# Attention values as narrow stationary operands in four column tiles, with the softmax sum as a second product

## The chip, the cores and the metric

One Trainium2 chip, and one of its cores. The metric is the device time of one execution in microseconds. The kernel before has a median of 1224.37 us over three runs (1224.03 to 1227.32).

## What is computed

Three blocks follow each other on an activation of 64 batches x 64 positions x 128 channels: a delta-rule attention, a gated product with eight experts (xattn), and a transformer layer (ffn). Each is followed by a layer norm. The change is in the third block's attention:

```
qkv = layer_norm(x) @ w_qkv + b_qkv          # q, k, v: 16 heads of 8 channels
scores = einsum('bqhd,bkhd->bhqk', q, k) / sqrt(8)
probs = softmax(scores, axis=-1)
ctx = einsum('bhqk,bkhd->bqhd', probs, v).reshape(B, T, D)
h = x + ctx @ w_o + b_o
# then layer_norm(h), top-2 routing over 8 experts, and the mixture of experts
```

## The kernel before, in words

The program is a chain of stages, one block of code for each engine in each stage. `attend_stage` does layer norm, attention, output projection, second layer norm and routing. The expert stage (`moe_stage`) begins when it is done.

The stage works on G = 8 groups of GB = 8 batches. A group is NU = 4 units of UB = 2 batches. For a unit n, TensorE (PE) makes the scores two units ahead (`scores`, L1526: 4 matmuls of 256 columns), VectorE (DVE) takes the row maximum and subtracts it (`shift`, L1792, L1794), ScalarE (ACT) exponentiates (L1686), PE turns the probabilities (`turn_probs`, L1536), ACT copies them to SBUF as `pT` (L1681), and PE mixes the values (`mix_values`, L1545). Every engine's order is written out by hand in its function `group`, with semaphores between them.

All of this is in float32. The profile records a float32 matmul as two weight loads and two matmuls, and a transpose as one of each.

In `mix_values` the stationary operand is a 128x128 block of `pT` (keys on rows, queries of two heads on columns) and the moving one 36 columns of `vx`: the values of two heads and a column of ones, for two pairs of heads. The result has queries on partitions, with the softmax sum in each ninth column. One unit is two halves b = 0, 1 of 4 matmuls each. They share one PSUM bank `ps_c`, so the mixing of unit n waits until unit n - 1 is read (`c_ready`):

```
last = nc.tensor.matmul(mix[:, b * 2 + rp, :, hp, :, :]...,
                        pT[b][:, rp * 2 + hp, :],
                        vx[j][:, (u * UB + b) * 2 + rp, :, hp, :, :]..., start=True, stop=True)
```

`divide` on DVE (L1805, L1810) takes the reciprocal of the sums (two instructions of 64 partitions, 16 elements each) and multiplies (two of 64 x 128) into `cx`. A group later, in unit u = 2, PE turns `cx` with four transposes (`turn_mix`, L1558), ACT copies the result out with the bias of the values in four instructions (`read_mix`, L1694, into `cT`), and PE multiplies by `w_o` in eight matmuls (`make_output`, L1566), two for each pair of batches, as even and odd heads lie in separate halves. DVE then adds the residual and starts the second layer norm (`residual`, L1819, L813 to L821), POOL takes the root (L827), and DVE normalises in unit u = 3 (`normalise_h`, L834 for `hh`). PE turns `hh` (`turn_h`, L1573) and makes the routing logits (`route`, L1579). `make_q`, `make_k` and `make_v` (L1503, L1507, L1517) of the next group stand between these, and all of them share the bank `ps_m`.

Of the kernel before, what the change touches and what calls it, by code (L numbers as in the profile page):

```python
# [35 lines left out]
P = 128  # L36
# [1228 lines left out]
def attend_stage(nc, a, w, scr, sem):  # L1265
# [17 lines left out]
     scored, maxed, shifted, exped, p_turned, p_copied, mixed, inverted, c_ready, c_turned, c_copied, o_proj,  # L1283
     x2_biased, h_ready, summed, hh_ready, hh_turned, h2_ready, routed, logits_ready, const, mask_made, w1_high, w1_split, numbered, chosen, counted,
     placed, slotted, addressed, recounted, emptied) = (
# [3 lines left out]
             "inverted", "c_ready", "c_turned", "c_copied", "o_proj", "x2_biased", "h_ready", "summed", "hh_ready",  # L1289
             "hh_turned", "h2_ready", "routed", "logits_ready", "const", "mask_made", "w1_high", "w1_split", "numbered",  # L1290
             "chosen", "counted", "placed", "slotted", "addressed", "recounted", "emptied"))
    dealt = w["dealt"]
    cols = w["cols"]
    with ExitStack() as ctx:
# [16 lines left out]
        xh = mem("xh", [P, TILES, D])  # L1311
# [14 lines left out]
        h2T = mem("h2T", [P, GT])  # L1326
# [17 lines left out]
        mix = ps_c[:, 0:UB * 16 * (HD + 1)].rearrange("p (n x y h d) -> p n x y h d", x=2, y=2, h=2, d=HD + 1)  # L1344
        mix_slots = ps_c[:, 0:UB * 16 * (HD + 1)].rearrange("p (n h d) -> p n h d", h=2, d=HD + 1)
# [7 lines left out]
        def _(sp):  # L1353
            sp.dma_start(wqkv[:].rearrange("p a d -> p (a d)"), a["L0_ffn_w_qkv"]).then_inc(weights_in, 16)
            for half in range(2):
                for b2 in range(2):
                    src = dram_ap(a["L0_ffn_w_o"], half * HD * D, [[2 * HD * D, H // 2], [D, HD], [1, D]])
                    sp.dma_start(wo[b2 * 64:(b2 + 1) * 64, half, :], src).then_inc(weights_in, 16)
                    src = dram_ap(a["L0_ffn_b_qkv"], 2 * D + half * HD, [[2 * HD, H // 2], [1, HD], [1, 1]])
                    sp.dma_start(bv[b2 * 64:(b2 + 1) * 64, half:half + 1], src).then_inc(weights_in, 16)  # L1360
# [11 lines left out]
        def _(pool):  # L1372
            for t in (*vx, *kx, cT):
                nc.gpsimd.memset(t[:], 0.0).then_inc(const, 1)
            pool.wait_ge(const, 5)
            for j in range(2):
                for half in range(2):
                    nc.gpsimd.memset(vx[j][half * S:(half + 1) * S, :, half, :, :, HD:HD + 1], 1.0).then_inc(const, 1)
            pool.wait_ge(const, 9)
            pool.wait_ge(weights_in, NW * 16)  # L1380
# [106 lines left out]
        def _(pe):  # L1487
# [103 lines left out]
            def group(g, j):  # L1591
                ahead, behind = not final(g), not first(g)
                for u in range(NU):
# [24 lines left out]
                    if u == 2 and behind:  # L1618
                        turn_mix(g - 1, 1 - j, ahead)
# [619 lines left out]
```

## Time and profile before

| | us |
|---|---|
| median of three runs | 1224.37 |
| the profiled execution, its own time | 1212.73 |
| its span | 1211.0 |
| PE busy over the span | 836.0 |
| DVE busy | 817.8 |
| ACT busy | 497.4 |
| POOL busy | 564.8 |

The profiled execution is 11.64 us below the median of the other runs. Changes are therefore summed against it and carried over to the median. Start times are counted from the span's start. The attention stage lies between about 655 and 1000 us, its loop over the groups between about 693 and 955 us. PE and PEld are two rows of one engine: matmuls, and weight loads that overlap them. A time in square brackets behind a row is idle time of that engine just before it, with the instruction that ended it.

### The profile page before, as it was taken

The numbers are of one execution on the slowest core, as the hardware profiler recorded it, in microseconds if no ns is written. First come the engines' busy times: TensorE is split into PE (matmuls) and PEld (weight loads), VectorE is DVE, ScalarE is ACT, GpSimd is POOL, SyncE is SP. The second block draws the span as 40 slices with busy tenths as digits, with TensorE's granted clock in tenths as the row PEclk, the third lists the DMA queues.
The fourth block names the chain that finished last, engine by engine and source line by source line (L and its number), as shares of the span: only waits on it lengthen the run. The fifth ranks groups of instructions, "written<-read, shape, count | busy, mean of one in ns | idle before, by whom it ended". The sixth has DMA issues, their size and how long they took to land. (4 is left out here: it accounts for less than half of the span.)

```text
span 1211.0 us, 16390 instructions
## 1 busy us (share of the span) xinstructions
PE 836.0 (69%) x4314; PEld 668.3 (55%) x4314; DVE 817.8 (68%) x2185; ACT 497.4 (41%) x932; POOL 564.8 (47%) x674
## 2 busy tenths in 40 slices
PE   3754905656677749989993698889887615999900
PEld 2324902333335628767771487777776614999900
DVE  1893829999993657888884476776786414555556
ACT  1873404544442334444441354445443103666600
POOL 1000316666662448778775133333444461666621
PEclk9875556787877569999996698999888656999965
DMA  4535993756701153334401300000000012222142
GB/s 113 197 126 77 352 346 98 207 145 196 211 13 36 35 114 95 70 70 97 101 11 36 117 1 1 8 12 19 19 19 18 19 36 56 73 81 76 54 124 84
DMA packets 83946, 107.89 MB, mean 89 GB/s; under 512 B 18656, under 2 KB 51347, under 8 KB 81696
## 3 DMA queue, kind: packets, MB, share of 16 engines
q1 hardware_dynamic: 65312, 77.80, 23.9%
q0 software_dynamic: 6992, 26.92, 5.8%
q10 hardware_dynamic: 11568, 2.31, 1.5%
q8 instruction: 31, 0.51, 0.2%
q14 instruction: 43, 0.35, 0.1%
HBM read 73.67 MB, written 34.24 MB: 89 GB/s over the span
## 5 line engine op out<-in xcount | busy, mean ns | idle before, releaser
L1239 POOL TENSOR_TENSOR xa_hid_lo<-xa_hid,xa_hid_hi 128x512 fp32r<-128x512 f32 x96 | 134.6, 1418 | 51.7 <-ACT xa_hid_hi L1169 51.5
L1169 ACT ACTIVATE xa_hid_hi<-xa_hid 128x512 fp32r<-128x512 f32 x128 | 79.9, 632 | 117.2 <-DVE xa_hid L1206 116.9
L710 POOL TENSOR_TENSOR qs<-state,qrep 128x512 f32<-128x512 f32 x64 | 80.8, 1272 | 65.8 <-PE ps_o L764 41.4
L1206 DVE SCALAR_TENSOR_TENSOR xa_hid<-xa_ps_h,xa_gates 128x512 f32<-128x512 f32 x128 | 85.3, 685 | 36.7 <-PE xa_ps_h L1114 28.4
L775 PE MATMUL ps_g<-wsel,esel 128*16 128x512 f32 x64 | 42.9, 760 | 96.2 <-POOL wsel L718 96.2
L2033 POOL DMA_INDIRECT mixed_scr<-mo_y,mo_where x78 | 77.0, 987 | 42.2 <-POOL mo_where L2030 30.3
L1545 PEld LDWEIGHTS at_ps_c<-at_vx,at_pT 128*128 128x128 f32 x512 | 69.6, 212 | 26.2 <-DVE at_cx L1810 21.1
L764 PE MATMUL ps_o<-qs,ident 128*128 128x256 f32 x256 | 83.7, 484 | 0.0
L764 PEld LDWEIGHTS ps_o<-qs,ident 128*128 128x128 f32 x256 | 58.8, 241 | 44.9 <-issue 33.6
L1545 PE MATMUL at_ps_c<-at_vx,at_pT 128*128 128x36 f32 x512 | 71.6, 293 | 14.6 <-DVE at_cx L1810 13.9
L668 ACT ACTIVATE state<-ps_state 128x256 f32<-128x256 f32 x128 | 42.2, 381 | 92.1 <-DVE ps_work L734 88.8
L2111 ACT ACTIVATE mo_gel<-mo_ps_h,mo_b 128x256 f32<-128x256 f32 x156 | 61.5, 475 | 39.2 <-PE mo_ps_h L2065 39.2
L2074 PE MATMUL mo_ps_y<-bT,mo_gel 128*128 x624 | 75.9, 275 | 0.0
L1526 PE MATMUL at_ps_s<-at_kx,at_qx 128*128 128x256 f32 x256 | 74.1, 442 | 0.4 <-DVE at_prob L1794 0.4
L2074 PEld LDWEIGHTS mo_ps_y<-bT,mo_gel 128*128 128x128 f32 x624 | 73.0, 192 | 0.0
L1681 ACT ACTIVATE at_pT<-at_ps_p 128x512 f32<-128x512 f32 x64 | 34.7, 594 | 80.0 <-PE at_ps_p L1536 80.0
L775 PEld LDWEIGHTS ps_g<-wsel,esel 128*16 128x16 f32 x64 | 3.8, 99 | 112.9 <-POOL wsel L718 74.4
L827 POOL TENSOR_TENSOR at_ln_rstd<-at_ln_var,halfpow 128x4 f32<-128x4 f32 x8 | 8.4, 1044 | 122.1 <-DVE at_ln_var L821 122.1
L1792 DVE TENSOR_REDUCE at_top<-at_ps_s 128x16 f32<-128x1024 f32 x32 | 39.2, 1224 | 37.0 <-PE at_ps_s L1526 36.4
L1112 PE MATMUL xa_ps_o<-xa_hid_hi,xa_pout 128*128 128x512 f32 x128 | 52.4, 410 | 14.3 <-DVE xa_hid_lo L1211 12.5
L1112 PE MATMUL xa_ps_h<-xa_x_hi,xa_pin 128*128 128x512 f32 x128 | 51.9, 405 | 12.3 <-DVE xa_hid L1206 8.7
L1526 PEld LDWEIGHTS at_ps_s<-at_kx,at_qx 128*128 128x128 f32 x256 | 55.0, 226 | 8.9 <-DVE at_prob L1794 0.8
(279 smaller groups left out, 2414.0 us busy)
## 6 DMA issues: line engine op xcount, KB each, us to landing
slots_scr<-empty_rows POOLq DMA_DIRECT2D x17, 1056.0 KB, 5.7
krep<-k_scr SPq DMA_DIRECT2D x64, 256.0 KB, 4.7
qrep<-q_scr SPq DMA_DIRECT2D x64, 256.0 KB, 6.9
xa_gates<-gate_scr SPq DMA_DIRECT2D x8, 2048.0 KB, 14.8
mo_rows<-slots_scr SPq DMA_DIRECT2D x39, 132.0 KB, 2.3
mo_mixed<-mixed_scr SPq DMA_DIRECT2D x8, 512.0 KB, 4.1
xs<-in_x_dram SPq DMA_DIRECT2D x8, 256.0 KB, 3.2
k_scr<-kT SPq DMA_DIRECT2D x8, 256.0 KB, 10.6
```

What stands on the lines that cost most here:

```text
L710: nc.gpsimd.tensor_tensor(qs[hc % 2][:, :, t % HC, :], kept[t % 2][:], qrep[c % 2][:, :, t % CH, :], ALU.mult).then_inc(qs_made, 1)
L764: last = nc.tensor.matmul(ps_o[hc % 2][:, 0:HC * B], w["ident"][:], qs[hc % 2][:, i, :, :].rearrange("p t b -> p (t b)"), start=(i == 0), ...
L775: nc.tensor.matmul(ps_g[:], esel[:, e, :, :].rearrange("p b e -> p (b e)"), wsel[e % 2][:], start=(e == 0), stop=(e == XE - 1)).then_inc(g ...
L1112: nc.tensor.matmul(out, w_hi[:, m, :], o_hi, start=start, stop=False)
L1169: nc.scalar.activation(hid_hi[m % NS][:], hid[m % NB][:], ACT.Identity).then_inc(high, 1)
L1206: nc.vector.scalar_tensor_tensor(out=hid[m % NB][:], in0=ps_h[m % NB][:], scalar=0.0, in1=gates[j][:, m // XC, :], op0=ALU.max, op1=ALU.mu ...
L1239: nc.gpsimd.tensor_tensor(hid_lo[m % NS][:], hid[m % NB][:], hid_hi[m % NS][:].bitcast(F32), ALU.subtract).then_inc(low_pool, 1)
L1526: last = nc.tensor.matmul(ps_s[u % 2][:, b * 2 + hp, :, :].rearrange("p r s -> p (r s)"), qx[j][:, u * UB + b, 2 * hp:2 * hp + 2, :].rearr ...
L1545: last = nc.tensor.matmul(mix[:, b * 2 + rp, :, hp, :, :].rearrange("p x h d -> p x (h d)"), pT[b][:, rp * 2 + hp, :], vx[j][:, (u * UB + ...
L2033: nc.gpsimd.indirect_dma_start(out=scr["mixed_scr"][:, :], out_offset=bass.IndirectOffsetOnAxis(ap=where[j % YR][:, n:n + 1], axis=0), in_ ...
L2074: last = nc.tensor.matmul(ps_y[j % 2][:, n * P:(n + 1) * P], gel[j % 2][:, c, n * P:(n + 1) * P], w["w2"][:, bass.ds((e * FC + c) * D, D)] ...
L2111: nc.scalar.activation(gel[j % 2][:, c, :], ps_h[c][:, 0:BS], ACT.Gelu_apprx_tanh, bias=b1[:, bass.ds(expert * FC + c, 1)]).then_inc(gelue ...
```

## The change

`mix_values` swaps the operands. The stationary one is now `vx`, 128 rows and 32 columns for each head of a set of four: eight of its columns hold values, at a place given by the row of heads (rp) and by which half of the partitions the keys lie in, and the rest is zero. The moving one is 64 columns of `pT`. The output of head h4 lies on partitions 32*h4 to 32*h4 + 31, and two matmuls (rp = 0, 1) add up in it. The softmax sums come from a second set of the same matmuls with `one_each`, a constant of ones and zeros, as stationary operand. A half now has 16 matmuls of 32 x 64 where it had 4 of 128 x 36.

The result has channels on partitions. `turn_mix` and `read_mix` are gone, `divide` is one reciprocal of 128 x 128 and one multiplication of 128 x 128 that writes `cT`, and `make_output` has 4 matmuls where it had 8 and stands where `turn_mix` stood. The bias of the values is multiplied by `w_o` once at the start and added to `bo`. `read_v` is four ACT instructions of 64 x 128 where it was two of 64 x 256. `xh` and `h2T` have one buffer where they had two.

The core of the diff:

```
-        wo, = mem("wo", [P, 2, D], 1)
+        wo, = mem("wo", [P, D], 1)
-        bv, = mem("bv", [P, 2], 1)
+        bv, = mem("bv", [P, 1], 1)
+        one_each, = mem("one_each", [P, 2, 32], 1)
-        xh = mem("xh", [P, TILES, D])
+        xh = mem("xh", [P, TILES, D], 1) * 2
-        vx = mem("vx", [P, GB * 2, 2, 2, 2, HD + 1])
+        vx = mem("vx", [P, GB * 2, RG, 32])
+        bv_wide = pT[0][:, 0, :]
-        rden = mem("rden", [P, UB * 8])
-        cx = mem("cx", [P, GB * 8, HD])
-        cT, = mem("cT", [P, NPR, 2, 2, S], 1)
+        rden = mem("rden", [P, UB, S])
+        cT = mem("cT", [P, GB, S])
+        mix, weight = (ps_c[:, i * UB * S:(i + 1) * UB * S].rearrange("p (b s) -> p b s", b=UB) for i in range(2))
...
             def mix_values(n, j, u, b):
+                if b == 0 and n == 0:
+                    pe.wait_ge(bias_wide, 3)
                 pe.wait_ge(p_copied, n * UB + (b + 3))
-                for rp in range(2):
-                    for hp in range(2):
-                        last = nc.tensor.matmul(mix[:, b * 2 + rp, :, hp, :, :].rearrange("p x h d -> p x (h d)"),
-                                                pT[b][:, rp * 2 + hp, :],
-                                                vx[j][:, (u * UB + b) * 2 + rp, :, hp, :, :].rearrange(
-                                                    "p x h d -> p x (h d)"), start=True, stop=True)
+                for out in (mix, weight):
+                    for rp in range(2):
+                        for h4 in range(RG):
+                            hp, h2 = h4 // 2, h4 % 2
+                            by = one_each[:, rp, :] if out is weight else vx[j][:, (u * UB + b) * 2 + rp, h4, :]
+                            last = nc.tensor.matmul(out[32 * h4:32 * h4 + 32, b, :], by,
+                                                    pT[b][:, rp * 2 + hp, h2 * S:(h2 + 1) * S], start=(rp == 0), stop=(rp == 1))
                 last.then_inc(mixed, 1)
 
-            def turn_mix(x, j, after_v):
+            def make_output(x, j, after_v):
                 pe.wait_ge(c_ready, x * NU + NU)
...
                 for p in range(NPR):
-                    last = nc.tensor.transpose(tiles_m[:, p, :], cx[j][:, p * 16:p * 16 + 16, :].rearrange("p n d -> p (n d)"),
-                                               w["ident"][:])
-                last.then_inc(c_turned, 1)
...
+                    last = nc.tensor.matmul(tiles_m[:, p, :], cT[j][:, 2 * p:2 * p + 2, :].rearrange("p b s -> p (b s)"),
+                                            wo[:], start=True, stop=True)
                 last.then_inc(o_proj, 1)
...
                     if u == 2 and behind:
-                        turn_mix(g - 1, 1 - j, ahead)
+                        make_output(g - 1, 1 - j, ahead)
...
-                    if u == 2 and behind:
-                        make_output(g - 1)
...
+            pe.wait_ge(bias_wide, 1)
+            nc.tensor.matmul(ps_c[:, 0:D], bv_wide, wo[:], start=True, stop=True).then_inc(bias_wide, 1)
...
+                    for rp in range(2):
+                        at = rp * 16 + r2 * HD
+                        last = nc.scalar.activation(dst[:, half * TILES:(half + 1) * TILES, rp, :, at:at + HD],
+                                                    src[:, :, rp * 2 + r2, :, :], ACT.Identity)
...
-                for half in range(2):
-                    rows = slice(half * S, (half + 1) * S)
-                    last = nc.vector.reciprocal(rden[u % 2][rows, :], mix_slots[rows, :, half, HD])
-                last.then_inc(inverted, 1)
+                nc.vector.reciprocal(rden[u % 2][:], weight).then_inc(inverted, 1)
                 dve.wait_ge(inverted, n + 1)
...
+                if u == 0 and n >= 2 * NU:
+                    dve.wait_ge(o_proj, n // NU - 1)
+                nc.vector.tensor_tensor(cT[j][:, u * UB:(u + 1) * UB, :], mix, rden[u % 2][:], ALU.mult).then_inc(c_ready, 1)
...
+            nc.vector.tensor_copy(bv_wide, bv[:].to_broadcast([P, P])).then_inc(bias_wide, 1)
             normalise_x(0, 0)
+            dve.wait_ge(bias_wide, 2)
+            nc.vector.tensor_tensor(bo[:], bo[:], ps_c[:, 0:D], ALU.add).then_inc(bias_wide, 1)
```

The order of PE's matmuls in the units u = 2 and u = 3 of a group before, from the last `make_v` on (`at_cx` is the mixed result, `at_ps_m` the shared bank):

```order
L1517 MATMUL at_ps_m<-at_wqkv,at_h1T 128x128 x4
L1545 MATMUL at_ps_c<-at_vx,at_pT 128x2x18 x4
L1558 MATMUL at_ps_m<-ident,at_cx 128x128 x4
L1545 MATMUL at_ps_c<-at_vx,at_pT 128x2x18 x4
L1566 MATMUL at_ps_m<-at_wo,at_cT 128x128 x8
L1526 MATMUL at_ps_s<-at_kx,at_qx 128x256 x4
L1536 MATMUL at_ps_p<-ident,at_prob 128x128 x8
```

The same place in the changed kernel:

```order
L1518 MATMUL at_ps_m<-at_wqkv,at_h1T 128x128 x4
L1551 MATMUL at_ps_c<-at_pT,at_vx 32x64 x8
L1551 MATMUL at_ps_c<-at_pT,at_one_each 32x64 x8
L1562 MATMUL at_ps_m<-at_wo,at_cT 128x128 x4
L1551 MATMUL at_ps_c<-at_pT,at_vx 32x64 x8
L1551 MATMUL at_ps_c<-at_pT,at_one_each 32x64 x8
L1527 MATMUL at_ps_s<-at_kx,at_qx 128x256 x4
L1537 MATMUL at_ps_p<-ident,at_prob 128x128 x8
```

The output projection now stands ahead of the second half of the mixing, and no transposes stand before it.

ACT's order at the same place before, in units u = 2 and u = 3 (`at_cT` is written by `read_mix`, `at_vx` by `read_v`):

```order
L1681 ACTIVATE at_pT<-at_ps_p 128x512 x2
L1676 ACTIVATE at_vx<-at_ps_m 64x8x4x8 x2
L1694 ACTIVATE at_cT<-at_ps_m,at_bv 64x4x64 x4
L1686 ACTIVATE at_prob<-at_prob 128x1024
L1681 ACTIVATE at_pT<-at_ps_p 128x512 x2
```

And in the changed kernel:

```order
L1679 ACTIVATE at_pT<-at_ps_p 128x512 x2
L1673 ACTIVATE at_vx<-at_ps_m 64x4x4x8 x4
L1684 ACTIVATE at_prob<-at_prob 128x1024
L1679 ACTIVATE at_pT<-at_ps_p 128x512 x2
```

The four instructions of `read_mix` are gone from between the values and the exponential, and the values take four instructions where they took two.

## Rows read from the trace of the kernel before

**Rows 1.** Windows of two groups: busy us (count) of each engine, clock, DMA share, GB/s

```profile
822.45:856.59 34.14, 30.07 (x190) 26.60 (x189) 24.86 (x65) 16.11 (x27) 14.59 (x23) 0.90 0.05 17
856.59:890.72 34.13, 30.06 (x189) 26.52 (x189) 24.84 (x65) 16.11 (x27) 14.59 (x23) 0.90 0.05 17
```

**Rows 2.** Timeline of PE through one group: start us, us, instruction, [idle before]

```profile
794.54 1.04 PE L1536 MATMUL at_ps_p<-ident,at_prob 128*128 128x128 f32 x8
795.42 1.02 PE L1507 MATMUL at_ps_m<-at_h1T,at_wqkv 128*128 128x512 f32 x2
797.42 1.97 PE L1545 MATMUL at_ps_c<-at_vx,at_pT 128*128 128x36 f32 x16 [0.98 <-DVE at_cx L1810]
...
805.51 0.98 PE L1545 MATMUL at_ps_c<-at_vx,at_pT 128*128 128x36 f32 x8
807.43 2.05 PE L1566 MATMUL at_ps_m<-at_wo,at_cT 128*128 128x128 f32 x16 [0.95 <-ACT at_cT L1694]
809.32 1.89 PE L1526 MATMUL at_ps_s<-at_kx,at_qx 128*128 128x256 f32 x8
811.05 1.04 PE L1536 MATMUL at_ps_p<-ident,at_prob 128*128 128x128 f32 x8
813.04 1.08 PE L1545 MATMUL at_ps_c<-at_vx,at_pT 128*128 128x36 f32 x8 [0.95 <-DVE at_cx L1810]
815.29 0.84 PE L1573 MATMUL at_ps_m<-ident,at_hh 128*128 128x128 f32 x4 [1.17 <-DVE at_hh L834]
815.93 1.76 PE L1545 MATMUL at_ps_c<-at_vx,at_pT 128*128 128x36 f32 x8
817.49 1.85 PE L1579 MATMUL at_ps_m<-at_wg,at_h2T 128*128 128x8 f32 x8
819.20 3.57 PE L1526 MATMUL at_ps_s<-at_kx,at_qx 128*128 128x256 f32 x8
```

**Rows 3.** Weight loads of the mixing and of make_v in the same group

```profile
797.42 1.86 PEld L1545 LDWEIGHTS at_ps_c<-at_vx,at_pT 128*128 128x128 f32 x16 [1.81 <-DVE at_cx L1810]
...
802.78 0.97 PEld L1517 LDWEIGHTS at_ps_m<-at_wqkv,at_h1T 128*128 128x128 f32 x8
```

**Rows 4.** Groups by line: busy us, mean ns | idle before, and its releasers

```profile
L1545 PE MATMUL at_ps_c<-at_vx,at_pT 128*128 128x36 f32 x512 | 71.6, 293 | 14.6 <-DVE at_cx L1810 13.9 <-ACT at_pT L1681 0.7
L1566 PE MATMUL at_ps_m<-at_wo,at_cT 128*128 128x128 f32 x128 | 20.9, 330 | 7.7 <-ACT at_cT L1694 7.7
L1573 PE MATMUL at_ps_m<-ident,at_hh 128*128 128x128 f32 x32 | 7.1, 360 | 14.5 <-DVE at_hh L834 14.5
```

**Rows 5.** Windows around a fall of the clock, columns as in rows 1

```profile
812.20:815.60 3.40, 1.39 (x11) 1.28 (x12) 3.23 (x8) 0.57 (x2) 3.09 (x7) 1.00 0.00 0
815.60:819.00 3.40, 3.40 (x20) 3.40 (x18) 3.33 (x8) 1.83 (x2) 2.40 (x4) 0.50 0.06 20
...
822.40:849.70 27.30, 23.23 (x165) 20.39 (x164) 20.71 (x56) 14.07 (x24) 9.58 (x17) 1.00 0.04 11
```

**Rows 6.** Timeline of DVE in units u = 2 and u = 3

```profile
809.62 0.69 DVE L1819 TENSOR_TENSOR at_h<-at_xb,at_ps_m 128x512 f32<-128x512 f32 x1 [4.27 <-PE at_ps_m L1566]
...
811.67 0.17 DVE L821 TENSOR_SCALAR at_ln_var<-at_ln_mean 128x4 f32<-128x4 f32 x1
...
811.85 0.51 DVE L1805 RECIPROCAL at_rden<-at_ps_c 64x16 f32<-64x16 f32 x2
812.40 0.59 DVE L1810 TENSOR_TENSOR at_cx<-at_ps_c,at_rden 64x128 f32<-64x128 f32 x2
813.08 2.16 DVE L834 TENSOR_SCALAR at_hh<-at_h,at_ln_mean,at_ln_rstd 128x128 f32<-128x128 f32 x4
```

**Rows 7.** Group of another stage's reciprocal, columns as in rows 4

```profile
L557 DVE RECIPROCAL sc_norm<-sc_norm 128x128 f32<-128x128 f32 x8 | 7.6, 953 | 0.3
```

**Rows 8.** Timeline of the stage's end: the last turn, copy and output

```profile
956.10 1.09 PE L1558 MATMUL at_ps_m<-ident,at_cx 128*128 128x128 f32 x4 [0.38 <-ACT at_logits L1705]
...
958.96 3.68 PE L1566 MATMUL at_ps_m<-at_wo,at_cT 128*128 128x128 f32 x16 [1.76 <-ACT at_cT L1694]
...
968.58 1.11 PE L1573 MATMUL at_ps_m<-ident,at_hh 128*128 128x128 f32 x4 [5.58 <-DVE at_hh L834]
```

**Rows 9.** Timeline of the stage's beginning

```profile
668.12 1.09 PE L1498 MATMUL at_ps_m<-ident,at_xh 128*128 128x128 f32 x4 [19.23 <-DVE at_xh L1776]
```

More of the change, by code:

```diff
@@ L1325, in attend_stage @@
         hx = mem("hx", [P, TILES, XCOLS])
-        h2T = mem("h2T", [P, GT])
+        h2T = mem("h2T", [P, GT], 1) * 2
         logits = mem("logits", [P, TILES, NE])
@@ L1354, in _ @@
             sp.dma_start(wqkv[:].rearrange("p a d -> p (a d)"), a["L0_ffn_w_qkv"]).then_inc(weights_in, 16)
-            for half in range(2):
[L1356 to L1360, printed above, removed]
+            for h4 in range(RG):
+                rows = slice(32 * h4, 32 * h4 + 32)
+                src = dram_ap(a["L0_ffn_w_o"], h4 * HD * D, [[RG * HD * D, RG], [D, HD], [1, D]])
+                sp.dma_start(wo[rows, :], src).then_inc(weights_in, 16)
+                src = dram_ap(a["L0_ffn_b_qkv"], 2 * D + h4 * HD, [[RG * HD, RG], [1, HD], [1, 1]])
+                sp.dma_start(bv[rows, :], src).then_inc(weights_in, 16)
             sp.dma_start(wg[:], a["L0_ffn_w_gate"]).then_inc(weights_in, 16)
@@ L1372, in _ @@
         def _(pool):
-            for t in (*vx, *kx, cT):
+            for t in (*vx, *kx, one_each):
                 nc.gpsimd.memset(t[:], 0.0).then_inc(const, 1)
@@ L1557, in turn_mix @@
                 for p in range(NPR):
-                    last = nc.tensor.transpose(tiles_m[:, p, :], cx[j][:, p * 16:p * 16 + 16, :].rearrange("p n d -> p (n d)"),
-                                               w["ident"][:])
-                last.then_inc(c_turned, 1)
-            def make_output(x):
-                pe.wait_ge(c_copied, x + 1)
-                for p in range(NPR):
-                    for half in range(2):
-                        last = nc.tensor.matmul(tiles_m[:, p, :], cT[:, p, half, :, :].rearrange("p b s -> p (b s)"),
-                                                wo[:, half, :], start=(half == 0), stop=(half == 1))
+                    last = nc.tensor.matmul(tiles_m[:, p, :], cT[j][:, 2 * p:2 * p + 2, :].rearrange("p b s -> p (b s)"),
+                                            wo[:], start=True, stop=True)
                 last.then_inc(o_proj, 1)
@@ L1673, in read_v @@
                     rows = slice(r2 * S, (r2 + 1) * S)
-                    src = ps_m[rows, :].rearrange("p (n x y d) -> p n x y d", x=2, y=4, d=HD)[:, :, r2, :, :]
-                    dst = vx[j][rows, half * GB:(half + 1) * GB, r2, :, :, 0:HD].rearrange("p n y h d -> p n (y h) d")
-                    last = nc.scalar.activation(dst, src, ACT.Identity)
+                    src = tiles_m[rows].rearrange("p b (r2 h d) -> p b r2 h d", h=RG, d=HD)
+                    dst = vx[j][rows].rearrange("p (b r1) h c -> p b r1 h c", r1=2)
+                    for rp in range(2):
+                        at = rp * 16 + r2 * HD
+                        last = nc.scalar.activation(dst[:, half * TILES:(half + 1) * TILES, rp, :, at:at + HD],
+                                                    src[:, :, rp * 2 + r2, :, :], ACT.Identity)
                 last.then_inc(v_read, 1)
@@ L1686, in exp @@
                 nc.scalar.activation(pv, pv, ACT.Exp).then_inc(exped, 1)
-            def read_mix(x):
-                act.wait_ge(c_turned, x + 1)
-                src = ps_m[:].rearrange("p (n h s) -> p n h s", n=NPR, h=2)
-                for b2 in range(2):
-                    rows = slice(b2 * 64, (b2 + 1) * 64)
-                    for half in range(2):
-                        last = nc.scalar.activation(cT[rows, :, half, b2, :], src[rows, :, half, :], ACT.Identity,
-                                                    bias=bv[rows, half:half + 1])
-                last.then_inc(c_copied, 1)
             def read_h2(x, j):
@@ L1719, in group @@
                         read_v(g + 1, 1 - j, 1)
-                    if u == 2 and behind:
-                        read_mix(g - 1)
                     if u == 3 and behind:
@@ L1802, in divide @@
                     read_ranks(ranks, j)
-                for half in range(2):
-                    rows = slice(half * S, (half + 1) * S)
-                    last = nc.vector.reciprocal(rden[u % 2][rows, :], mix_slots[rows, :, half, HD])
-                last.then_inc(inverted, 1)
+                nc.vector.reciprocal(rden[u % 2][:], weight).then_inc(inverted, 1)
                 dve.wait_ge(inverted, n + 1)
-                for half in range(2):
-                    rows = slice(half * S, (half + 1) * S)
-                    last = nc.vector.tensor_tensor(cx[j][rows, u * 16:u * 16 + 16, :], mix_slots[rows, :, half, 0:HD],
-                                                   rden[u % 2][rows, :].unsqueeze(2).to_broadcast([S, UB * 8, HD]),
-                                                   ALU.mult)
-                last.then_inc(c_ready, 1)
+                if u == 0 and n >= 2 * NU:
+                    dve.wait_ge(o_proj, n // NU - 1)
+                nc.vector.tensor_tensor(cT[j][:, u * UB:(u + 1) * UB, :], mix, rden[u % 2][:], ALU.mult).then_inc(c_ready, 1)
             def residual(x, j):
```

24 lines of the change are left out of this document (11 added, 13 removed).

## The prediction

> **What bounds the kernel now.** The change lies in the attention stage, so I read that stage alone. The windows of two of its groups come first [rows 1]: a group takes 34.1 us, PE is busy for 30.1 of them, DVE for 24.9, ACT for 16.1. PE sets the pace, and each microsecond of PE in the loop is one of the span unless it falls into a wait. The timeline of PE comes next [rows 2]. In it a steady group has four waits: 0.98 us for the divided result in unit u = 1, 0.95 us for ACT's copy ahead of the output projection, 0.95 us again for the divided result in u = 3, and 1.17 us for the normalised `hh`: 4.05 us together. After the last of these the same instructions take about twice as long. The windows around that place [rows 5] show why: PE was busy for 1.39 of 3.40 us, and then its granted clock fell from 2.4 to 1.2 GHz (0.50) for 6.8 us, with 27.3 us at full clock behind it. This comes back in every steady group, six times in all.
>
> **The mixing itself.** Before, it is bound by weight loads. 16 loads take 1.86 us and 8 take 0.97 us [rows 3], so one more costs (1.86 - 0.97) / 8 = 0.111 us. There are 512 of them [rows 4]: 56.8 us at full clock. The profile has 2 records for a float32 matmul, so the changed mixing has 64 halves x 16 x 2 = 2048 pairs of load and matmul. No row shows a load of 32 columns with 64 moving ones, so I bound a pair:
> - By the load alone: 0.111 us for 128 columns gives 0.028 us for 32. This is the lower end, and needs that matmuls of different column tiles run beside each other.
> - By the moving columns one after another: the 8 score matmuls of 256 columns start at 809.32 and the next work starts at 811.05 [rows 2], 0.216 us each, so 64 columns take 0.054 us, with the load of 0.028 us under it.
> - With load and columns one behind the other: 0.028 + 0.054 = 0.082 us. As dear as a pair now, 0.111 us, is the upper end.
>
> I take 0.054 us: it is nearest to a row in which loads do lie under the moving columns. Then the mixing takes 2048 x 0.054 = 110.6 us, **+53.8 us** of PE.
>
> **What goes on PE.** 32 transposes of the result at 0.11 us (8 of them from 794.54 to 795.42 [rows 2]) are 3.5 us. The output projection falls from 128 pairs to 64, at 0.111 us: 7.1 us. Together **-10.6 us**.
>
> **Waits.** Those for ACT's copy, 7.7 us in all [rows 4], go with the copy itself; what the projection now waits for there, the values of the next group, is an ACT row that ended before PE came. In u = 1 PE comes later by the longer half (1.73 against 0.89 us, 0.84), while `divide` gets 0.13 us longer: the reciprocal of 128 x 128 takes 0.95 us [rows 7] and the multiplication 0.29, against 0.51 + 0.59 now [rows 6]. So 0.98 + 0.13 - 0.84 = 0.27 us stay. In u = 3, counted from the start of the projection: it takes 0.9 us, the residual and the statistics 2.2 us (809.62 to 811.84 [rows 6]), `divide` 1.3, so DVE is ready at 4.5 us. PE has 0.9 + 1.73 + 1.73 + 0.88 = 5.2 us of work until it asks: no wait. `hh` takes 2.16 us more [rows 6] and is ready at 6.7 us, as late as PE, which asks at 5.2 + 1.73 = 7.0 us. So of the 13.9 us of waits for the divided result some 2 stay, and of the 14.5 us for `hh` [rows 4] only the 5.6 us at the very end [rows 8]. Sum: -7.7 - 11.9 - 8.9, **-28.5 us**. What is late next is PE itself; DVE's 24.9 us a group stay below it.
>
> **Clock.** Under 1.2 GHz stand half a mixing (1.76 against 0.98 us), the routing (1.85 against 0.97, the time of 8 other pairs [rows 3]) and the scores (3.57 against 1.89) [rows 2]: 3.3 us lost a group. If PE no longer idles before it, the clock has no gap to fall in. Six groups: **-20 us**. If it falls all the same, nothing is saved, and the narrow pairs under it cost double.
>
> **Ends of the stage.** At the end PE runs at 1.2 GHz [rows 8], so the transposes and the half projection cost double there: **-1.3 us** more. At the beginning one copy on DVE and one matmul stand ahead of the first turn, which is itself waited for [rows 9]: **+0.7 us** by the length of half of those four. ACT's longer `read_v` (4 instructions for 2, about 0.3 us) and the larger memsets are hidden: by PE's scores and transposes, and by the 19 us in which PE has nothing yet [rows 9]. The single buffers of `xh` and `h2T` are read within the unit that writes them. No DMA is added, and no queue has more behind it.
>
> **Sum.** +53.8 - 10.6 - 28.5 - 20 - 1.3 + 0.7 = -5.9 us. The profiled execution had 1212.7 us and would have 1206.8; the median of the runs stands 11.6 us above it, so I expect 1224.4 - 5.9 = **1218.5 us**. The sum is small between large terms: its own range, with a clock that falls in two groups of six, and pairs of 0.048 to 0.058 us, is 1205 to 1234.
>
> **Rival 1, the column tiles overlap.** Four column tiles have their own weights and their own partitions of PSUM, so the second record of one head and the first of the next can run together. A pair costs 0.030 to 0.040 us then. At 0.035: +14.9 us for the mixing; the half is 1.12 us, so that the wait in u = 1 stays near 0.9 us and that for `hh` near 1.0 (waits -17 in place of -28.5); the clock may still fall in some groups (-13). Sum 14.9 - 10.6 - 17 - 13 - 0.6 = -26 us, **1198 us**, down to 1181 at 0.030 and a full clock. For it: the tiles share nothing that the trace names. Against it: no row shows two matmuls running at once. The Trainium skill, TensorE: Matmul & The Clock Gate, Part 3, has matmuls whose outputs lie in different 32-partition groups run concurrently (2.38 times for three tiles, at 512 columns); by that rule this rival is the case, and no run here shows it yet.
>
> **Rival 2, slower: the array empties between wide and narrow work.** Every half of the mixing is entered from and left to a 128-column matmul, 128 changes in all. If each waits until the running matmul has left the array, it costs what a matmul's 293 ns [rows 4] stand over its 111 ns of spacing, 0.18 us: +23 us. Those gaps also bring the clock's fall back (no -20 us). From a sum of -5.9 that gives +17 us with the clock kept, +37 without: **1241 to 1262 us**, 1250 in the middle. With pairs at 0.082 us in place of 0.054 it is +57 us alone, some 1275. It decides from the point where a pair with its share of the change passes 0.057 us, at which my sum is zero. For it: a pair already has 64 moving columns for a quarter of the array's output. Against it: nothing in the trace changes the shape often enough to show a gap. The Trainium skill, TensorEngine Tiling, Key Properties, says that changing the tiling mode drains the engine, and its section on instruction overhead warns against taking the tiling factor from a dimension that is already small; by these this rival is the case.
>
> **Rival 3, the change doesn't move the bound.** Pairs at 0.054 us and no waits left, but the clock falls as before: -5.9 + 20, and 1 us for the narrow pairs under it, +15 us, **1239 us**. For it: much of a group is still transposes and short matmuls.
>
> **How the numbers follow.** Forecast 0.38, rival 1 0.30, rival 2 0.22, rival 3 0.10. A measurement of this kernel can tell about 0.3%, 3.7 us, from no change. Faster than 1220.7: all of rival 1 and half of the forecast's own range, 0.49. Within 0.3%: 0.12 of the forecast's range. Slower: the rest, 0.39. The range of 8 in 10 reaches from 1187, in the lower half of rival 1, to 1264, the top of rival 2 without dearer pairs.
>
> **What the profile after would show.** The mixing's line with 2048 matmuls; the spacing of its pairs is the first thing to read: 8 narrow matmuls (16 records) in 0.86 us for the forecast, 0.56 for rival 1, 1.3 or more for dear pairs. No transposes of `at_cx`. PE's wait for `at_hh` near nothing, the clock column of a group's window near 1.00. For rival 2, a gap of about 0.2 us between the last score or transpose and the first narrow matmul, on both sides of each half. I am wrong if PE is no longer the busiest engine in the loop, if the group stays at 34.1 us with PE waiting for DVE's longer reciprocal, or if narrow pairs stand above 0.06 us.

## The result and the profile after

The changed kernel takes 1182.42 us in the median (1180.89 to 1188.17, four runs), the kernel before 1224.2 us (1222.97 to 1227.32). The ratio is 0.9674, 95% interval 0.9638 to 0.971: 3.3% faster, some 40 us. The prediction said 1218.5 us, with 1187 as the low end of its range.

| | before | after |
|---|---|---|
| median, us | 1224.2 | 1182.42 |
| profiled execution, us (span) | 1212.73 (1211.0) | 1181.0 (1179.3) |
| PE busy over the span | 836.0 | 806.0 |
| DVE busy | 817.8 | 825.6 |
| ACT busy | 497.4 | 485.7 |

The loads of one unit's mixing in the changed kernel, from the timeline of PEld. These rows answer to [rows 3]:

```profile
786.83 0.27 PEld L1551 LDWEIGHTS at_ps_c<-at_pT,at_vx 128*32 128x32 f32 x16 [4.22 <-DVE at_cT L1792]
787.03 0.30 PEld L1551 LDWEIGHTS at_ps_c<-at_pT,at_one_each 128*32 128x32 f32 x16
787.25 0.30 PEld L1551 LDWEIGHTS at_ps_c<-at_pT,at_vx 128*32 128x32 f32 x16
787.47 0.30 PEld L1551 LDWEIGHTS at_ps_c<-at_pT,at_one_each 128*32 128x32 f32 x16
```

The start times are to be read: 16 pairs begin every 0.22 us, so a pair takes 0.22 / 16 = 0.014 us. The durations of single rows overlap and say nothing of the rate. Inside a half the matmuls begin in bursts of four: of the 16 for the values that begin at 794.48, four have begun by 794.50 us, eight by 794.58, twelve by 794.64 and all by 794.69. From burst to burst it is 0.055 us, four matmuls in the time that the prediction gave to one. The prediction had 0.054 us, and its lowest bound was 0.028. A half of the mixing takes 0.45 us where it took 0.89 [rows 3] and was forecast at 1.73.

The timeline of PE through the same group, for [rows 2]:

```profile
782.41 1.02 PE L1508 MATMUL at_ps_m<-at_h1T,at_wqkv 128*128 128x512 f32 x2
786.83 0.43 PE L1551 MATMUL at_ps_c<-at_pT,at_vx 128*32 128x64 f32 x16 [3.40 <-DVE at_cT L1792]
787.08 0.41 PE L1551 MATMUL at_ps_c<-at_pT,at_one_each 128*32 128x64 f32 x16
...
794.16 0.39 PE L1584 MATMUL at_ps_c<-at_earlier,ones 128*128 128x32 f32 x2
794.48 0.43 PE L1551 MATMUL at_ps_c<-at_pT,at_vx 128*32 128x64 f32 x16
794.72 0.41 PE L1551 MATMUL at_ps_c<-at_pT,at_one_each 128*32 128x64 f32 x16
795.24 1.13 PE L1562 MATMUL at_ps_m<-at_wo,at_cT 128*128 128x128 f32 x8
796.30 0.43 PE L1551 MATMUL at_ps_c<-at_pT,at_vx 128*32 128x64 f32 x16
...
800.09 0.43 PE L1551 MATMUL at_ps_c<-at_pT,at_vx 128*32 128x64 f32 x16 [0.34 <-DVE at_cT L1792]
...
802.18 0.66 PE L1569 MATMUL at_ps_m<-ident,at_hh 128*128 128x128 f32 x4 [1.43 <-DVE at_hh L834]
```

The transposes and ACT's copy are gone, and the output projection starts without a wait, but for 0.5 us once in the loop. But PE still waits for DVE. In u = 1 of this group it waits 3.40 us, and the row of DVE behind it is a chain: `read_q`, `choose_first`, `divide`. The list of PE's waits in the loop says how much in all (engine, line, waited for: us, times, longest):

```profile
PE at_ps_c L1551 <- DVE at_cT L1792: 13.5, 11, 3.4
PE at_ps_m L1569 <- DVE at_hh L834: 11.5, 7, 2.9
PE at_ps_m L1518 <- ACT at_kx L1661: 4.0, 3, 1.7
```

Before:

```profile
PE at_ps_c L1545 <- DVE at_cx L1810: 13.9, 13, 2.7
PE at_ps_m L1573 <- DVE at_hh L834: 8.9, 7, 2.8
PE at_ps_m L1566 <- ACT at_cT L1694: 5.9, 7, 0.9
```

The first did not shrink and the second grew.

The 3.40 us are not all due to the longer reciprocal. `choose_first` took longer too. One of its instructions, with POOL's beside it, after and before:

```profile
782.82 2.00 DVE L1820 TENSOR_TENSOR at_cand<-at_cand,rank 128x32 f32<-128x32 f32 x1
783.50 1.26 POOL L1457 TENSOR_TENSOR at_xb<-x,at_bo 128x512 f32<-128x512 f32 x1
```

```profile
793.36 1.28 POOL L1456 TENSOR_TENSOR at_xb<-x,at_bo 128x512 f32<-128x512 f32 x1
795.44 0.19 DVE L1841 TENSOR_TENSOR at_cand<-at_cand,rank 128x32 f32<-128x32 f32 x1
```

The same instruction took 2.00 us where it had taken 0.19, and it ended with POOL's (784.82 and 784.76 us). In four of the loop's six groups with a `choose_first` this instruction and the one before it (L1818) now fall among POOL's instructions of 128 x 512 elements and take 0.46 to 2.00 us; in the other two, and in every group before the change, they take 0.19. That is 4.5 us more of DVE in the loop, straight ahead of the division that PE waits for. The change brought these instructions of DVE and POOL together in time; that they hold each other up is read from this coincidence and from the run with `choose_first` moved, below, where each takes 0.19 us again.

The stage's loop, from the first to the last matmul of the mixing, as one window of each kernel (columns of [rows 1]). Before, then after:

```profile
695.40:953.70 258.30, 223.82 (x1398) 198.78 (x1396) 182.84 (x449) 118.19 (x197) 100.57 (x146) 0.89 0.04 11
```

```profile
693.40:923.20 229.80, 192.04 (x2849) 156.86 (x2848) 188.68 (x387) 107.48 (x197) 100.12 (x146) 0.90 0.04 14
```

The loop is 28.5 us shorter, of the 31.7 us between the two profiled executions. Ahead of it and behind it little moves. In the loop PE is busy 32 us less and DVE 6 us more, and the clock is at 0.90 as it was at 0.89. What PE is not busy, 34.5 us before, is 37.8 after. One group alone takes 30.72 us where it took 34.1 [rows 1]:

```profile
822.15:852.87 30.72, 26.09 (x368) 21.21 (x367) 25.73 (x55) 14.01 (x26) 14.62 (x22) 0.89 0.06 19
```

Each run below is read by its loop, since the stages ahead of it, which no kernel here changes, end anywhere between 653 and 662 us. There is one trace of each run, and the two of the changed kernel have loops of 229.8 and 228.4 us.

### The profile page after: what moved, and what is told of

It is laid out like the page before. It is cut to its first block and busy times, and to the rows that moved or that the text cites. A ratio compares the mean times of both kernels' runs of the same rounds, so it can differ in the third digit from the quotient of the medians.

```text
span 1179.3 us, 19220 instructions
## 1 busy us (share of the span) xinstructions
PE 806.0 (68%) x5756; PEld 626.4 (53%) x5756; DVE 825.6 (70%) x2123; ACT 485.7 (41%) x932; POOL 564.2 (48%) x674
## 5 line engine op out<-in xcount | busy, mean ns | idle before, releaser
L1112 PE MATMUL xa_ps_h<-xa_x_hi,xa_pin 128*128 128x512 f32 x128 | 52.2, 407 | 10.8 <-DVE xa_hid L1206 7.2
L1114 PE MATMUL xa_ps_h<-xa_x_hi,xa_pin 128*128 128x512 f32 x128 | 51.1, 399 | 0.0
L1113 PE MATMUL xa_ps_h<-xa_x_lo,xa_pin 128*128 128x512 f32 x128 | 51.1, 399 | 0.0
```

Of the source, the lines that this page charges most:

```text
L1112: nc.tensor.matmul(out, w_hi[:, m, :], o_hi, start=start, stop=False)
L1113: nc.tensor.matmul(out, w_hi[:, m, :], o_lo, start=False, stop=False)
```

## The experiments

**Does the order of the heads matter?** The two matmuls of one head follow each other:

```
-                    for rp in range(2):
-                        for h4 in range(RG):
+                    for h4 in range(RG):
+                        for rp in range(2):
```

> The changed kernel, with the two matmuls of one head (rp = 0 and 1) one behind the other in place of the four heads first, so that neighbours lie in the same column tile. Theory (the gain comes from four column tiles running at once, four pairs of load and matmul in 56 ns): the overlap needs neighbours in different tiles, a half of the mixing takes about 0.9 us or more in place of 0.45, that is +0.4 us x 64 = up to 28 us of PE; part of it falls into PE's waits for DVE, so the time is 8 to 28 us above the changed kernel's 1182. Rival (the tiles don't overlap, the pairs are short because narrow loads and matmuls are): the order does not matter, same time within 3 us.

Measured: 1187.58 us against 1182.42, the loop 228.3 against 229.8 us. The timeline of PE:

```profile
803.97 0.45 PE L1551 MATMUL at_ps_c<-at_pT,at_vx 128*32 128x64 f32 x16
804.22 0.44 PE L1551 MATMUL at_ps_c<-at_pT,at_one_each 128*32 128x64 f32 x16
```

16 pairs still begin within 0.25 us. In the profiled execution, 1188.12 us, what is lost against 1181.0 lies ahead of the loop. So the form of the theory that needs neighbours in different tiles fell, and the rival stood: narrow pairs might simply be cheap.

**One tile or four.** 16 idle matmuls behind each half, into unused columns of the bank, all to partitions 0 to 31 (shown), or in turn to the four tiles, with `at = 32 * (i % 4)`:

```
+                for i in range(16):
+                    at = 0
+                    last = nc.tensor.matmul(ps_c[at:at + 32, 256:320], one_each[:, 0, :], pT[b][:, 0, 0:S],
+                                            start=True, stop=True)
```

> The changed kernel, with 16 more matmuls of 32 columns behind every half of the mixing, all into one column tile (partitions 0 to 31, unused columns of the bank). The output is the reference's. The reordering of the heads did not change a half's 0.45 us, so the question is what makes a pair short. Theory (each column tile runs at the rate of its moving columns, 0.056 us a pair, and the four run side by side): the 32 extra pairs take about 1.8 us a half, and the stage's loop grows by 60 to 110 us. Rival (narrow pairs take 0.014 us wherever they go): 0.45 us a half, and the loop grows by 15 to 29 us.

> The same 16 extra matmuls a half, spread over the four column tiles in turn. Both theories expect 0.45 us for the 32 extra pairs, 29 us of PE in all, of which the loop shows 15 to 29 us; the difference to the run with one tile is what tells them apart (theory: 45 us or more, rival: none).

One tile: 1241.63 us, loop 284.6 us. Its timeline of PE:

```profile
802.84 1.95 PE L1555 MATMUL at_ps_c<-at_pT,at_one_each 128*32 128x64 f32 x32
804.72 0.28 PE L1579 MATMUL at_ps_m<-at_wg,at_h2T 128*128 128x8 f32 x1
```

Four tiles: 1190.08 us, loop 227.8 us:

```profile
804.11 0.41 PE L1551 MATMUL at_ps_c<-at_pT,at_one_each 128*32 128x64 f32 x16
804.33 0.63 PE L1555 MATMUL at_ps_c<-at_pT,at_one_each 128*32 128x64 f32 x32
804.89 0.38 PE L1566 MATMUL at_ps_m<-at_wo,at_cT 128*128 128x128 f32 x1
```

The same 32 pairs take 804.72 - 802.84 = 1.88 us in one tile and 0.56 us in four, both with the change back to wide work. Inside one tile a pair takes 0.056 to 0.059 us, the rate of its 64 moving columns that the prediction had from the scores (0.054). The four tiles run side by side, each at that rate. Together with the first run it says that they do so even where four pairs of one tile stand in a row, as long as work for the others is close behind. One rival is left by the pair of runs alone: all 16 matmuls in one tile also write the same place of PSUM. The changed kernel's trace speaks against the place as the limit. From the values to the sums the matmuls go on to other places, and the step between bursts stays at 0.055 us. The Trainium skill, TensorE: Matmul & The Clock Gate, Part 3, has such matmuls run concurrently. This trace agrees, with 0.056 us against 0.014.

The expectation for one tile was 60 to 110 us more in the loop, and it is 55, since nearly all of PE's waits were used up: 3.9 us are left of 37.8. With four tiles 15 to 29 us more were expected and none came. That is not for want of idle work. From the start of the sums to the next wide matmul there are 0.78 us (804.11 to 804.89), where it takes 0.34 us without idle work (806.29 to 806.63 in the run with the wide matmul ahead, below): 0.44 us a half, 28 us in all. The 0.56 us above include the change back to wide work, which the half has in any case. The window of this run, beside that of the run with one tile:

```profile
702.90:930.70 227.80, 201.40 (x4894) 170.86 (x4896) 192.11 (x387) 107.57 (x197) 100.00 (x146) 0.99 0.05 15
```

```profile
700.40:985.00 284.60, 280.73 (x4897) 252.10 (x4896) 187.19 (x387) 107.55 (x197) 101.47 (x147) 1.00 0.04 12
```

The clock column went from 0.90 to 0.99: 46 us at 1.2 GHz became 7, and half of the difference, some 20 us, is time that PE gets back. PE's time that is not busy fell from 37.8 to 26.4 us. The two together make up for the 28 us. The medians show no gain: 1190.08 us, ratio 0.9712 (0.9655 to 0.9769), against 0.9674 for the changed kernel.

**What a change of shape costs.** One wide matmul with 8 moving columns a half, between values and sums (shown), or ahead of both, with `if out is mix`:

```
+                    if out is weight:
+                        nc.tensor.matmul(ps_c[:, 256:264], w["ident"][:], wg[:], start=True, stop=True)
```

> The changed kernel, with one matmul of 128 stationary and 8 moving columns between the values and the sums of every half, so that the shape changes two more times a half. If a change of shape drains the array (0.18 us each): against the run with the same matmul ahead of the half, where no change is added, 128 changes more, up to +23 us of PE, and a gap of about 0.18 us on either side of it. If it costs nothing: same loop within 3 us.

> The same wide matmul of 8 moving columns ahead of the values of every half, next to other wide work. It costs its own two pairs, 0.22 us a half, 14 us of PE, of which the loop shows 7 to 14 us.

Measured: 1192.37 and 1192.97 us, loops of 231.7 and 235.1 us. Timeline of PE with the wide one between:

```profile
806.02 0.43 PE L1553 MATMUL at_ps_c<-at_pT,at_vx 128*32 128x64 f32 x16
806.38 0.39 PE L1548 MATMUL at_ps_c<-at_wg,ident 128*128 128x8 f32 x2
806.70 0.43 PE L1553 MATMUL at_ps_c<-at_pT,at_one_each 128*32 128x64 f32 x16
```

and ahead of both:

```profile
806.04 0.43 PE L1553 MATMUL at_ps_c<-at_pT,at_vx 128*32 128x64 f32 x16
806.29 0.41 PE L1553 MATMUL at_ps_c<-at_pT,at_one_each 128*32 128x64 f32 x16
806.63 1.16 PE L1564 MATMUL at_ps_m<-at_wo,at_cT 128*128 128x128 f32 x8
```

From values to sums it is 0.68 us with the wide matmul between and 0.25 without. The matmul itself costs 0.22 (two pairs), so two changes of shape cost 0.21 us, 0.1 each. In the changed kernel that is 128 x 0.1 = 13 us of PE, where rival 2 had 23. The Trainium skill, TensorEngine Tiling, Key Properties, says that a change of tiling mode drains the engine. The trace agrees that something is paid, and gives 0.1 us for it, about half of the 0.18 us that I had as a full drain. In the loop's time it could not be seen: the kernel with more changes had the shorter loop, at a clock of 0.95 against 0.91. So the price is read from the spacing alone. The wide matmul ahead of each half lengthened the loop by 5 to 7 us, where 7 to 14 were expected.

**The turn by itself.** Four transposes of `cT`, four ACT copies of 64 x 256 in place in the bank, and the projection behind the second half again:

```
+                    last = nc.tensor.transpose(tiles_m[:, p, :], cT[j][:, 2 * p:2 * p + 2, :]..., w["ident"][:])
+                last.then_inc(c_turned, 1)
...
+                        last = nc.scalar.activation(src[rows, :, half, :], src[rows, :, half, :], ACT.Identity)
+                last.then_inc(c_copied, 1)
```

> The changed kernel, with the turn put back as idle work: four transposes of cT into the shared bank, four ACT copies of 64 x 256 in place in that bank, and the output projection behind the second half of the mixing as before, waiting for ACT. The output is the reference's. It prices the removal of the turn. Theory (the mixing gives the larger part, the turn about 0.45 us of PE and 0.95 us of wait a group, 8 groups and twice that at the end): +8 to +16 us over 1182. Rival (most of the gain is the turn's chain through ACT, with the later residual behind it): +25 us or more.

Measured: 1201.05 us, ratio to before 0.9828 (0.9755 to 0.9902), loop 245.8 us. The turn is worth 16 us of the loop, as much as the theory allowed at most, and some 18 of the 40 us of the medians, which is above its 8 to 16 us and below the rival's 25. Not all of it is the 4 us that PE is busy longer and the 5.2 us in which PE waits for the copies: the wait for the division grew as well, from 13.5 to 19.4 us in the loop. Its wait is in the timeline of PE:

```profile
801.08 0.63 PE L1562 MATMUL at_ps_m<-ident,at_cT 128*128 128x128 f32 x4
801.64 0.43 PE L1551 MATMUL at_ps_c<-at_pT,at_vx 128*32 128x64 f32 x16
801.88 0.41 PE L1551 MATMUL at_ps_c<-at_pT,at_one_each 128*32 128x64 f32 x16
803.07 1.16 PE L1569 MATMUL at_ps_m<-at_wo,at_cT 128*128 128x128 f32 x8 [0.77 <-ACT at_ps_m L1702]
```

**DVE's reciprocal.** Doubled, the first into unused columns of the bank:

```
+                nc.vector.reciprocal(ps_c[:, 256:384].rearrange("p (b s) -> p b s", b=UB), weight)
                 nc.vector.reciprocal(rden[u % 2][:], weight).then_inc(inverted, 1)
```

> The changed kernel, with every reciprocal of 128 x 128 done twice (the first into unused columns of the same bank), 0.95 us more on DVE in each of 32 units. If DVE's chain to the divided result bounds the loop in all four units of a group, +25 to +31 us. If it does so in u = 1 and u = 3 only, where PE waits for it, +12 to +20 us. If PE still bounds the loop as the prediction had it, under 8 us.

Measured: 1190.54 us, 8.1 us more, and the loop is 238.2 us, 8.4 us more:

```profile
698.60:936.80 238.20, 193.92 (x2848) 158.35 (x2848) 207.72 (x418) 107.49 (x197) 100.08 (x146) 0.88 0.04 13
```

That is just above the 8 us named for a loop that PE still bounds, and below the 12 to 20 us for two units bound by DVE. The run is weaker than it was meant to be. The second reciprocals add 28 us of instructions, but DVE's busy time in the loop rises by 19 us only. A part came back in `normalise_h`, which stands behind the division: its 28 instructions take 11.3 us where they took 16.7, as they now begin when POOL's instruction beside them is nearly over. In the loop the wait for the divided result grew from 13.5 to 26.2 us, that for `hh` shrank from 11.5 to 5.7. And the clock was 0.88 against 0.90, some 55 us at 1.2 GHz against 46, which is worth some 4 of the 8.4 us. The run shows that DVE's chain is what PE waits for at the division. It does not show that DVE bounds a group.

**Moving choose_first.** From u = 0 to u = 1 on DVE, out of the way of the division:

```
-                    if u == 0 and routing(g):
-                        choose_first(g - 2, j)
                     if u == 1 and routing(g):
+                        choose_first(g - 2, j)
                         choose_second(g - 2, j)
```

> The changed kernel, with DVE's choose_first of group g - 2 moved from unit u = 0, where it stands ahead of the division that PE waits for, to u = 1 behind the next shift. Theory (in u = 1 PE now waits for DVE's chain read_q, choose_first, divide, 13.5 us in all in the loop): 1.2 us less in six groups, 4 to 9 us faster than 1182. Rival (DVE is full, and what moves comes back as a later wait in u = 2 or u = 3): within 3 us.

Measured: 1184.8 us (1176.42 to 1187.45), no difference that this spread can show; loop 224.0 us, 5.8 less. Each instruction of `choose_first` takes some 0.2 us here, so moving it also took it out of POOL's way. The waits for `at_cT` fell from 13.5 to 3.0 us, as wanted, and what took their place was ACT's read of the keys, 4.0 us before the move; the wait for `hh` stayed:

```profile
PE at_ps_m L1518 <- ACT at_kx L1661: 12.1, 7, 1.7
PE at_ps_m L1569 <- DVE at_hh L834: 11.5, 7, 2.9
```

**Variants on top of it,** with the changed kernel beside them on the same chip. A quarter of the keys read by DVE (for rows 96 to 127, ahead of the shift in u = 1):

```
+                nc.vector.tensor_scalar(kx[j][96:128, :, 3, :], batches_m[96:128], cols[96:128, C_QKV + 1:C_QKV + 2], None,
+                                        ALU.add).then_inc(k_part, 1)
```

> The changed kernel once more, beside the three that follow, as their measure, and to see how far its stage's loop and the place where the stage begins move from one execution to the next. 1180 to 1190 us; loop within 3 us of the 229.8 of the first trace.

> choose_first moved to u = 1 as in the run before, and one of the four quarters of the keys read by DVE in place of ACT (0.7 us off ACT's 2.8 us, which PE waited for in u = 1 once the division came early: 12.1 us in the loop). Theory (that wait is real time): 3 to 6 us less than with the moved choose_first alone, loop 218 to 222 us. Rival (DVE's extra 0.7 us makes its own chain late again): loop 224 us or more.

> The moved choose_first, and the 16 idle matmuls over four tiles behind each half. Those alone added 29 us of PE work and the loop came out 2 us shorter, with 6.8 us at half clock in place of 46. Theory (the idle work pays for itself by keeping PE's clock up): 224 us or a little less. Rival (the clock was chance): loop 235 us or more, with half clock as often as without them.

> All three together: choose_first moved, a quarter of the keys on DVE, idle matmuls. If waits and clock add up: loop 215 to 220 us, some 1172 us in all. If PE is then full of idle work: no better than the split alone.

| | median, us | loop, us | clock in the loop |
|---|---|---|---|
| changed kernel again | 1183.79 | 228.4 | 0.91 |
| choose_first moved, keys split | 1182.32 | 227.6 | 0.90 |
| choose_first moved, idle matmuls | 1175.06 | 221.7 | 0.98 |
| all three | 1179.86 | 224.3 | 0.98 |

The split of the keys lost: its wait fell to 7.3 us, but 8.6 us came up at the same bank for the division before the rank matmuls, DVE's chain late again, as the rival had it. The idle matmuls came out best. With them the loop is at 0.98 of the full clock:

```profile
700.60:922.30 221.70, 200.79 (x4897) 170.49 (x4896) 184.83 (x387) 107.53 (x197) 99.74 (x146) 0.98 0.05 15
```

This kernel has the lowest median here, with a ratio to before of 0.9612 (0.9561 to 0.9662), 8.7 us under that of the changed kernel beside it, though the two intervals overlap. All three together missed the 215 to 220 us that were expected if waits and clock add up. Against the split alone, idle matmuls made the median 2.5 us lower, within the spread. So a gain of the idle matmuls by themselves is not shown in the time of the whole program, only in the clock.

> The changed kernel with choose_first moved and 8 idle matmuls a half in place of 16. If half the idle work holds the clock as well: half clock still under 15 us, loop 1 to 3 us less than the 221.7 us with 16. If not: half clock 20 us or more, loop 224 us or more.

With 8 idle matmuls a half the loop was 219.6 us, but the clock stood at half for 17 us of it, between the two bounds expected, and the median was 1177.67 us, ratio 0.9621 (0.9592 to 0.9649): the same as with 16.

**The kernel before, three more times.** The medians differ by 40 us and the two first traces by 31.7.

> The kernel before, profiled again. Its first profiled execution was 11.6 us below the median of the others; the two profiled executions differ by 31.7 us, the medians by some 40. If the 8 to 10 us lie in the stage's loop (the clock's fall landing in worse places), the loop is 262 to 270 us here, not 258.3. If they lie ahead of the stage, which the change does not touch, its beginning moves from 654.9 to 660 us or later and the loop stays within 2 us.

> The same once more, for the spread: same two readings as for the run before it.

> A third look at the kernel before, to have as many as of the changed kernel and its variants with the same preceding stages: same two readings.

The three executions took 1230.13, 1219.88 and 1226.79 us, with loops of 274.0, 261.4 and 270.6 us; the stage began at 657 to 658 us. So of what the first trace lacked, 2 to 4 us lie ahead of the stage and 3 to 16 us in the loop, and neither reading of the expectation fits as it stands. The windows of the first and the second:

```profile
697.10:971.10 274.00, 240.13 (x1398) 212.93 (x1396) 182.87 (x449) 118.17 (x197) 100.43 (x146) 0.83 0.03 11
```

```profile
699.30:960.70 261.40, 226.73 (x1398) 201.88 (x1396) 182.76 (x449) 118.12 (x197) 100.29 (x146) 0.88 0.03 11
```

DVE's busy time is the same to 0.1 us; what differs is the clock, 0.83 against 0.88. With two levels, a share of 1 - 0.83 = 0.17 lost means twice that, 93 us, at 1.2 GHz. The first trace had 57 us (0.89), these three 93, 63 and 81. The changed kernel had 46 and 41 us. So the trace on which the prediction was made is the shortest of the four. The four traces have a mean loop of 266 us and the two of the changed kernel 229: 37 us, and this is where the 40 us of the medians lie.

**Idle work in the kernel before.**

```
+                for i in range(16):
+                    at = 32 * (i % 4)
+                    last = nc.tensor.matmul(ps_c[at:at + 32, 288:352], w["ident"][:, 0:32], pT[b][:, 0, 0:S],
+                                            start=True, stop=True)
```

> The kernel before, with 16 idle matmuls of 32 columns over four column tiles behind each half of its mixing: 0.56 us a half, 36 us more of PE work. The looks at it gave loops of 258, 261, 271 and 274 us, with 56 to 90 us at half clock. If the clock's fall is a cost of its own that idle work buys back, the loop is 255 to 270 us in spite of the 36 us, with under 15 us at half clock. If PE's work alone sets the loop, 290 us or more.

Measured: 1236.69 us, ratio 1.0102 (1.007 to 1.0134), loop 272.3 us at a clock of 0.95. That lies between the two expectations. A half of the mixing with its idle matmuls takes 1.58 us to the next instruction (below), where it took 0.90 (804.14 to 805.04 in the first trace), so the idle work is 43 us here, not 36, as two changes of shape a half come with it:

```profile
779.92 1.06 PE L1545 MATMUL at_ps_c<-at_vx,at_pT 128*128 128x36 f32 x8
780.91 0.65 PE L1551 MATMUL at_ps_c<-at_pT,ident 128*32 128x64 f32 x32
781.50 0.66 PE L1562 MATMUL at_ps_m<-ident,at_cx 128*128 128x128 f32 x4
```

It cost 6 us over the mean loop and 11 us in the medians (1225.48 before). The rest was made up for in two ways: the time at 1.2 GHz fell from 74 us in the mean to 27, and PE's waits from 34 to 22 us.

## Why the prediction was wrong, by its own steps

**The mixing** is the step that failed. Of the two bounds the one was called "by the load alone" and the other "by the moving columns one after another", and I took 0.054 us as the row in which loads lie under columns. The rate was right for one tile, 0.056 us. Wrong was that the four tiles would take turns. With 0.014 us the term is 2048 x 0.014 - 56.8 = -28 us in place of +53.8. The lower bound was wrong too: 0.028 us took the loads to be one behind the other, and 16 of them take 0.22 us, half of that. The trace was to show 16 records in 0.86 us for the forecast and 0.56 for rival 1, and it shows 0.22. Rival 1 was the right mechanism and its 0.035 us was too dear by a factor of 2.5. That its low end, 1181 us, lies beside the measured 1182 is luck: it stands for pairs of 0.030 us with the clock never falling, and the clock was at 1.2 GHz for 46 us.

**What goes on PE** held: the projection is 8 pairs a group in place of 16, 1.06 us from 795.24 to 796.30 with the change of shape behind it, and the transposes are gone. What was left out here was the 0.1 us of each change of shape, +13 us.

**The waits** did not go. -28.5 us was forecast (two terms of its working are 0.01 and 0.1 us off, 0.13 for 0.14 and 4.5 for 4.4, which changes nothing), and only ACT's 5.9 us in the loop went; those for the division and `hh` are 13.5 and 11.5 us where they were 13.9 and 8.9, and 4.3 us of new waits for ACT's copies of `h1T` and `h2T` came. The reasoning itself held under its own condition, a longer mixing: in the run with 16 idle matmuls in one tile these waits are 0.4 us and nothing, and the clock never falls. With a shorter mixing PE comes to each wait earlier, by 0.89 - 0.45 us less two changes of shape, some 0.2 us a half, and DVE comes later. The reciprocal took 0.95 us, as forecast from another stage's row. What the forecast left out is that `choose_first` would meet POOL's instructions, 4.5 us in the loop. Of the prediction's signs of being wrong none came: PE is still the busiest engine, but only just, with 26.1 us a group against DVE's 25.7, where it was 30.1 against 24.9. In the second trace of the changed kernel the two are level over the loop, 188.4 and 188.6 us.

**The clock** was put at -20 us. Against the trace shown, it is 57 us at 1.2 GHz before and 46 after, worth 5 us. Against the mean of four traces, 74 us before, it is worth about 15. The forecast tied it to PE's waits, and as these stayed, so did the falls: the clock column of a group was to be near 1.00 and is 0.89.

**The ends** moved by little, as forecast: from the last mixing to the end of the span there are 257.3 us before and 256.1 after.

**The sum by what was measured**, against the first trace: -28 (mixing) - 9 (transposes, projection in the seven groups of the loop) + 13 (changes of shape) + 3 (PE not busy, 34.5 us in the loop before and 37.8 after) - 5 (clock) = -26 us, against -28.5 measured. The share of each is argued from rows, and 2.5 us have no term. Shown by runs is that the turn is worth 16 us of the loop, and that tiles overlap. What is not shown is why PE's clock falls more often in one execution of the kernel before than in another: that stays open.

## What to carry to other kernels

In float32, a product with 32 stationary columns a head cost the time of its 64 moving columns in one column tile (0.056 us), and four such tiles ran side by side. It beat a wide product with 36 moving columns, which was bound by its loads of 128 columns (0.111 us), although each change between the two shapes cost 0.1 us. A layout in which the next product can use the result as it stands saves a turn, a copy and a wait between three engines, here about half of the gain. When work on PE is taken away, look at what the other engines will now do at the same time: DVE's `choose_first` fell beside POOL's instructions and one of its instructions took ten times as long. Before a term is taken from one trace, look whether the clock column moves between executions, for a loop with many short waits can be some 15 us longer in the next one.

## What the runs showed that was not expected

- Idle matmuls over four column tiles, 0.44 us a half and 28 us in all, lengthened the changed loop by nothing (227.8 against 229.8 and 228.4 us). The granted clock rose from 0.90 to 0.99 of full, and 11 us of PE's time that was not busy were filled.
- Loads of 32 columns keep up with it: 16 in 0.22 us, 0.014 us each, where 128 columns take 0.111. That they run four at a time, as the matmuls do, is the likely reading and is not shown by a run of its own.
- An instruction of DVE on 128 x 32 elements took 0.19 us by itself and up to 2.00 us beside one of POOL's on 128 x 512.
- A reciprocal on DVE takes 0.95 us for 128 elements a partition and 0.26 for 16, some 0.006 us an element, where a multiplication of 128 takes 0.29 us in all. With the sums repeated for each channel it was the dearest part of the new `divide`.
